# Aggregating from x with a scaled adjacency instead of from stored normalised rows

### What is the reference?

```python
def gnn(x, W1, W2, b):                       # called with W1 = W2 = adj
    A = einsum('od,bdn->bon', W1, x)
    C = einsum('od,bdn->bon', W2, x) + b[None, :, None]
    pre = A[:, :, None, :] + (C - A)[:, :, :, None]
    return max(relu(pre), axis=-1)           # one number per row

def ffn(x, gate_w, w1, w3, w2, sw1, sw3, sw2):   # 64 experts, the best 2 of each row, 512 slots
    scores = sigmoid(x @ gate_w.T)
    ...                                      # rows are put into the slots of their experts
    y = (silu(buf @ w1) * (buf @ w3)) @ w2   # per expert
    routed = sum over the 2 experts of y[slot] * weight
    shared = (silu(x @ sw1) * (x @ sw3)) @ sw2
    return shared + routed

x = x + gnn(layernorm(x), adj, adj, b)
x = x + ffn(layernorm(x), ...)
```

### Which lines change?

The aggregation now takes x itself. A layer norm multiplies a tile by one scale per row and adds one shift per row, and a row of the tile is summed over by the matmul; so the scales go into the adjacency (`adj_scaled`, one matrix per tile, made by ScalarE) and the shifts become one number per output row, made for all tiles by one matmul ahead of the second stage. Scales and shifts are kept from the first stage in `norm_all`. x is loaded once per group into the place of `xn_rows`, and ScalarE copies it from there into `res`; the second load of x is gone.

```diff
         # first stage, ScalarE
                         act.wait_ge(norm_step[q], 4 * (i + 1))
+                        act.activation(norm_all[:, 2 * i + q], norm[q][:], ACT.Copy).then_inc(norm_saved[q], 1)
         # first stage, GpSimd
                         wait_reuse(pool, ln_done[q], i, G)
+                        wait_reuse(pool, norm_saved[q], i, 1)
         # between the stages, TensorE, then VectorE
+                for q in range(2):
+                    pe.wait_ge(norm_saved[q], NG // 2)
+                pe.matmul(psP[:, 0:B], adjT[:], norm_all[:, :, 1, :], start=True, stop=True).then_inc(s_shift, 1)
+                dve.wait_ge(s_shift, 1)
+                dve.wait_ge(s_raw, 48)
+                dve.tensor_scalar(norm_all[:, :, 1, :], psP[:, 0:B].rearrange("p (g t) -> p g t", t=G),
+                                  bias[:, 0:1], None, ALU.add).then_inc(shift_done, 1)
         # third stage, SyncE (DMA)
-                def load_rows(i, q):
-                    row0 = (2 * i + q) * G * D
-                    wait_reuse(sp, gnn_done[q], i, G // 2)
-                    sp.dma_start(xn_rows[q], xn_dram[bass.ds(row0, G * D)].rearrange("(t d) n -> d t n", t=G))\
-                        .then_inc(xn_loaded[q], 16)
-                def load_residual(i, q):
+                def load_x(i, q):
                     tile0 = (2 * i + q) * G
-                    wait_reuse(sp, out_stored[q], i, 16)
-                    sp.dma_start(res[q][:], x[bass.ds(tile0, G)].rearrange("t d n -> d t n"))\
-                        .then_inc(res_loaded[q], 16)
+                    wait_reuse(sp, res_copied[q], i, 1)
+                    wait_reuse(sp, gnn_done[q], i, 1)
+                    sp.dma_start(x_rows[q], x[bass.ds(tile0, G)].rearrange("t d n -> d t n"))\
+                        .then_inc(xr_loaded[q], 16)
...
-                load_rows(1, 0)
+                load_x(1, 0)
                 def step(c):
                     i, q = c
                     store(i, q)
+                    if not isinstance(i, int) or 2 * i + q + 3 < NG:
+                        load_x(i + 1 + q, 1 - q)
                     if not isinstance(i, int) or i + 2 < NG // 2:
                         load(i + 2, q)
-                    if not isinstance(i, int) or 2 * i + q + 3 < NG:
-                        load_rows(i + 1 + q, 1 - q)
-                    if not isinstance(i, int) or i + 1 < NG // 2:
-                        load_residual(i + 1, q)
         # third stage, ScalarE, between the hidden copies of bb and the pair scaling of c
+                    if a:
+                        i, q = a
+                        wait_reuse(act, neigh_done[q], i, 2)
+                        act.activation(norm_now[q][:], norm_all[:, 2 * i + q], ACT.Copy).then_inc(adj_done[q], 1)
+                        wait_reuse(act, gnn_done[q], i, 1)
+                        act.wait_ge(adj_done[q], (G + 1) * i + 1)
+                        for t in range(G):
+                            act.activation(adj_scaled[q][:, t, :], adjT[:], ACT.Copy,
+                                           scale=norm_now[q][:, 0, t:t + 1]).then_inc(adj_done[q], 1)
+                    if bb:
+                        i, q = bb
+                        act.wait_ge(xr_loaded[q], 16 * (i + 1))
+                        wait_reuse(act, out_stored[q], i, 16)
+                        act.activation(res[q][:], x_rows[q], ACT.Copy).then_inc(res_copied[q], 1)
         # third stage, VectorE
-                        dve.tensor_scalar(neigh[q][:], neigh_max[q][:], bias[:, 0:1], 0.0, ALU.add, ALU.max)\
+                        dve.tensor_tensor(neigh_sum[q][:], neigh_max[q][:], norm_now[q][:, 1, :], ALU.add)\
+                            .then_inc(neigh_done[q], 1)
+                        dve.wait_ge(neigh_done[q], 2 * i + 1)
+                        wait_reuse(dve, first_done[q], i, G)
+                        dve.tensor_scalar(neigh[q][:], neigh_sum[q][:], 0.0, None, ALU.max)\
                             .then_inc(neigh_done[q], 1)
...
-                                dve.wait_ge(res_loaded[q], 16 * (i + 1))
+                                dve.wait_ge(res_copied[q], i + 1)
         # third stage, TensorE
-                        pe.wait_ge(xn_loaded[q], 16 * (i + 1))
+                        pe.wait_ge(xr_loaded[q], 16 * (i + 1))
                         wait_before(pe, gmax_done, bb, G // 2)
-                        for j in range(G // 2):
-                            pe.matmul(psA[j][:], adjT[:],
-                                      xn_rows[q][:, 2 * j:2 * j + 2, :].rearrange("p t n -> p (t n)"),
-                                      start=True, stop=True).then_inc(gnn_done[q], 1)
+                        for t in range(G):
+                            pe.wait_ge(adj_done[q], (G + 1) * i + t + 2)
+                            last = pe.matmul(psA[t // 2][:, t % 2 * N:(t % 2 + 1) * N], adj_scaled[q][:, t, :],
+                                             x_rows[q][:, t, :], start=True, stop=True)
+                        last.then_inc(gnn_done[q], 1)
```

More of the change, by code:

```diff
@@ L151, in build @@
         rec_all = sb("rec_all", [P, NG, REC], F32)
+        norm_all = sb("norm_all", [P, NG, 2, G], F32)
+        norm_now = sb2("norm_now", [P, 2, G], F32)
+        adj_scaled = sb2("adj_scaled", [P, G, P], F32)
         tok_all = sb("tok_all", [P, NG, 2, G], F32)
@@ L196, in build @@
         s_const = sem("s_const")
-        s_raw = [sem(f"s_raw{k}") for k in range(3)]
+        s_raw = sem("s_raw")
         s_wT = sem("s_wT")
@@ L202, in build @@
         norm_step = sem2("norm_step")
+        norm_saved = sem2("norm_saved")
+        s_shift = sem("s_shift")
+        shift_done = sem("shift_done")
         ln_done = sem2("ln_done")
@@ L283, in build @@
         tok_now = sb2("tok_now", [P, 2, G], F32)
-        xn_rows = [work_a[q][:, 2816:2816 + G * N].rearrange("p (t n) -> p t n", t=G) for q in range(2)]
+        x_rows = [work_a[q][:, 2816:2816 + G * N].rearrange("p (t n) -> p t n", t=G) for q in range(2)]
         neigh_max = sb2("neigh_max", [P, G], F32)
+        neigh_sum = sb2("neigh_sum", [P, G], F32)
         neigh = sb2("neigh", [P, G], F32)
@@ L289, in build @@
         x2_loaded = sem2("x2_loaded")
-        xn_loaded = sem2("xn_loaded")
+        xr_loaded = sem2("xr_loaded")
+        adj_done = sem2("adj_done")
         gnn_done = sem2("gnn_done")
@@ L309, in build @@
         res_done = sem2("res_done")
-        res_loaded = sem2("res_loaded")
+        res_copied = sem2("res_copied")
         out_stored = sem2("out_stored")
@@ L347, in _ @@
                 load(0, 1)
-                sp.dma_start(adj_raw[:], adj).then_inc(s_raw[0], 16)
-                sp.dma_start(gate_raw[:], gate_w).then_inc(s_raw[1], 16)
-                sp.dma_start(bias[:], b.rearrange("(d a) -> d a", a=1)).then_inc(s_raw[2], 16)
+                sp.dma_start(adj_raw[:], adj).then_inc(s_raw, 16)
+                sp.dma_start(gate_raw[:], gate_w).then_inc(s_raw, 16)
+                sp.dma_start(bias[:], b.rearrange("(d a) -> d a", a=1)).then_inc(s_raw, 16)
                 for k, w in enumerate((sw1, sw3)):
@@ L426, in store @@
                         .then_inc(out_stored[q], 16)
[L428 to L434, removed]
+                load_x(0, 0)
+                load_x(0, 1)
                 load(1, 0)
                 load(1, 1)
-                load_rows(1, 0)
+                load_x(1, 0)
                 def step(c):
@@ L681, in _ @@
                 run_stages(act, step, 3, E // 2)
+                act.wait_ge(shift_done, 1)
                 for q in range(2):
@@ L711, in step @@
                         act.activation(tok_now[q][:], tok_all[:, 2 * i + q], ACT.Copy).then_inc(tok_set[q], 1)
-                        act.wait_ge(neigh_done[q], i + 1)
+                        act.wait_ge(neigh_done[q], 2 * (i + 1))
                         act.wait_ge(tok_set[q], i + 1)
@@ L879, in step @@
                         for j in range(G // 2):
-                            dve.wait_ge(gnn_done[q], G // 2 * i + j + 1)
+                            dve.wait_ge(gnn_done[q], i + 1)
                             dve.reduce_max(neigh_max[q][:, 2 * j:2 * j + 2],
@@ L889, in step @@
                         dve.wait_ge(gmax_done[q], G // 2 * (i + 1))
+                        dve.wait_ge(adj_done[q], (G + 1) * i + 1)
+                        dve.tensor_tensor(neigh_sum[q][:], neigh_max[q][:], norm_now[q][:, 1, :], ALU.add)\
+                            .then_inc(neigh_done[q], 1)
+                        dve.wait_ge(neigh_done[q], 2 * i + 1)
                         wait_reuse(dve, first_done[q], i, G)
-                        dve.tensor_scalar(neigh[q][:], neigh_max[q][:], bias[:, 0:1], 0.0, ALU.add, ALU.max)\
+                        dve.tensor_scalar(neigh[q][:], neigh_sum[q][:], 0.0, None, ALU.max)\
                             .then_inc(neigh_done[q], 1)
@@ L921, in _ @@
                     dve.wait_ge(h_hi_done[q], E // 2)
```

(6 more changed lines are left out.)

### What does the profiler show before the change?

How to read it: one execution, slowest core, us unless ns; L and a number is a source line. 1 busy time by engine, 2 the same in 40 slices (tenths; PEclk the granted TensorE clock), 3 DMA queues, 4 the chain that set the end, 5 groups by cost and what they waited for, 6 DMA issues and landing times.

```text
span 965.5 us, 20205 instructions
## 1 busy us (share of the span) xinstructions
PE 856.5 (89%) x4793; PEld 688.4 (71%) x4809; DVE 767.7 (80%) x1900; ACT 612.6 (63%) x1734; POOL 723.5 (75%) x917
## 2 busy tenths in 40 slices
PE   5887887776499999999999989899999989999975
PEld 5555555553388888888888878688777868778764
DVE  3999999997567777777777767498899868887865
ACT  5888889985466676666667666455455535544542
POOL 4999999996677777677777674477777577777574
PEclk9999999998699999999999999999999989999988
DMA  6666666763378888778888876879999879999975
GB/s 199 227 224 223 233 238 220 245 230 117 100 243 270 272 268 262 261 249 266 271 276 268 270 240 217 308 246 306 287 326 306 274 256 304 314 307 306 292 239 169
DMA packets 156085, 244.49 MB, mean 253 GB/s; under 512 B 16096, under 2 KB 123040, under 8 KB 156064
## 3 DMA queue, kind: packets, MB, share of 16 engines
q1 hardware_dynamic: 131488, 177.11, 54.0%
q0 software_dynamic: 24576, 67.14, 23.9%
HBM read 160.30 MB, written 83.89 MB: 253 GB/s over the span
## 4 chain that ended last, share of the span: by engine, by line
POOL 33%; PE 28%; issue 19%; DMA 9%; ACT 7%; DVE 2%; POOLq 0%; SPq 0%; ACTq 0%; DVEq 0%
POOL work_a L565 21%; PE bank L274 19%; PE bank L995 6%; POOL xn L549 4%; ACT pos_junk L599 3%; DMA xn<-xn_rows,token_now 3%; POOL posdot L492 3%; DMA xn_columns<-work_b 2%; ACT xn L618 2%; DMA work_a<-slot_rows,slot_now 2%; POOL norm L505 1%; POOL seen L519 1%; PE bank L945 1%; POOL tagged L531 1%; POOL mask L515 1%
## 5 line engine op out<-in xcount | busy, mean ns | idle before, releaser
L565 POOL DMA_INDIRECT work_a<-slot_rows,slot_now x256 | 251.5, 982 | 111.1 <-issue 87.9
L549 POOL DMA_INDIRECT xn<-xn_rows,token_now x248 | 255.2, 1029 | 82.7 <-issue 78.2
L716 ACT ACTIVATE work_a<-work_a,neigh,tok_now 128x256 f32<-128x256 f32 x128 | 66.6, 590 | 90.5 <-DMA work_a<-slot_rows,slot_now 89.1
L761 DVE TENSOR_SCALAR work_a<-slot_iota,rec 128x512 bf16<-128x512 f16 x256 | 105.4, 472 | 10.2 <-ACT pos_junk L599 10.0
L839 DVE TENSOR_TENSOR work_b<-work_b,bank 128x512 f32<-128x512 f32 x64 | 44.1, 688 | 82.7 <-PE bank L274 45.0
L274 PE MATMUL bank<-xT_hi,w_hi 128*128 128x512 f32 x256 | 106.8, 417 | 0.5 <-issue 0.5
L274 PE MATMUL bank<-xT_hi,sw_hi 128*128 128x512 f32 x256 | 101.5, 396 | 3.0 <-DVE xT_lo L869 3.0
L274 PE MATMUL bank<-xT_hi,w_lo 128*128 128x512 f32 x256 | 100.9, 394 | 0.0
L274 PE MATMUL bank<-xT_lo,sw_hi 128*128 128x512 f32 x256 | 100.5, 392 | 0.0
L274 PE MATMUL bank<-xT_hi,sw_lo 128*128 128x512 f32 x256 | 100.4, 392 | 0.0
L274 PE MATMUL bank<-xT_lo,w_hi 128*128 128x512 f32 x256 | 99.9, 390 | 0.0
(11 more groups left out here) (123 smaller groups left out, 2367.8 us busy)
## 6 DMA issues: line engine op xcount, KB each, us to landing
slot_rows<-x_in SPq DMA_DIRECT2D x64, 512.0 KB, 4.2
work_a<-in_L_ffn_w_dram SPq DMA_DIRECT2D x192, 128.0 KB, 2.8
x_in<-in_x_dram SPq DMA_DIRECT2D x32, 512.0 KB, 3.8
xn_rows<-xn SPq DMA_DIRECT2D x32, 512.0 KB, 4.6
xn_columns<-work_b SPq DMA_DIRECT2D x32, 512.0 KB, 5.3
xn<-xn_columns SPq DMA_DIRECT2D x32, 512.0 KB, 5.8
work_a<-xn_rows SPq DMA_DIRECT2D x32, 512.0 KB, 7.7
res<-in_x_dram SPq DMA_DIRECT2D x32, 512.0 KB, 7.2
```

The source lines that it names most:

```text
L549: pool.indirect_dma_start(out=rows[q][:, s, :], out_offset=None, in_=xn_dram, in_offset=bass.IndirectOffsetOnAxis(ap=now[:, s:s + 1], axis ...
L565: pool.indirect_dma_start(out=pair_rows[q][:, k, :], out_offset=None, in_=y_dram, in_offset=bass.IndirectOffsetOnAxis(ap=slot_now[q][:, k: ...
L716: act.activation(pair_rows[q][:, TOPK * t, :], pair_rows[q][:, TOPK * t, :], ACT.Identity, bias=neigh[q][:, t:t + 1], scale=tok_now[q][:, ...
L761: dve.tensor_scalar(at_pos[q][:, k, :], slot_iota[:], rec[q][:, k:k + 1], None, ALU.is_equal)\
```

### What were the times without the change?

| What | Value |
|---|---|
| profiled execution, time | 967.21 us |
| profiled execution, span | 965.5 us |
| granted TensorE clock, mean | 0.972 |
| PE busy | 856.5 us (89%) |
| GpSimd (POOL) busy | 723.5 us (75%) |
| VectorE (DVE) busy | 767.7 us (80%) |
| ScalarE (ACT) busy | 612.6 us (63%) |
| HBM read / written | 160.30 MB / 83.89 MB |
| chain that ended last, largest shares | POOL 33%, PE 28%, issue 19%, DMA 9%, ACT 7% |

### Did it help?

The kernel needs nearly the same time, 0.43% more.

The changed kernel takes 968.2 us (median, 963.83 to 975.76) against 965.97 us before in the same comparison: a ratio of 1.0043, 95% interval 1.0024 to 1.0062. That is 4 us, or 0.4%, slower (0.0043 x 966 = 4.2 us; 2.3 to 6.0 us by the interval). The ratio is estimated from the fast runs alone and is not the quotient of the two medians, which lie 2.2 us apart. The profiled executions are single ones; that of the changed kernel, 963.83 us with a span of 962.0 us, is the shortest of its runs, so the traces show paces and waits and cannot show where the 0.4% lies.

A forecast was written before the change was run, and what follows sets the result against it. The prediction took GpSimd's gathers to bound the last third, with ScalarE's loop becoming about as long. It summed 966 + 8 (late gathers or stores) + 3 (first stage) = 977 us, range 957 to 1005.

The forecast's parts named there:

- GpSimd sets the pace: Last third of the kernel: GpSimd's gathers bound it, about 10.2 us per group of eight, untouched by the change.
- The removed load eases the queues, which GpSimd hardly waits for: Last third: 512 KB less load per group relieves DMA queues; GpSimd's idle time is 27.6 of 28.2 us own issue.
- The rival that part of GpSimd's stalls would vanish with the traffic: Last third: stores and gathers land sooner, ScalarE's loop stays below GpSimd's; about 960 us, no separate chance given.
- ScalarE's loop becomes about 9.9 us, without slack: Last third: 7.04 us plus added copies and scalings makes 9.9 us per group, about as long as GpSimd's loop.
- a late gather or store would no longer be absorbed: Last third: lateness now delays the loop, 0.25 us per group, 8 us over 32 groups.
- Some 3 us in the first stage: First stage: one more ScalarE copy, about 0.1 to 0.2 us per group, lengthens a chain through ScalarE.

### Why was the prediction off?

**The main cause of the outcome.** In the third stage GpSimd issues 256 gathers, one after the other, and the stage takes as long as that takes: 339.6 us from the first to the last start before the change, 335.8 us in the profiled execution after it. The change neither adds nor removes a gather, and GpSimd waits for no other engine: for VectorE, which frees its buffers, it waited 1.2 us in the whole stage before and 2.5 us after, and its other idle time within the stage is its own issue. Leaving out two of eight in the kernel before saved 21 us (946.38 against 967.64 us), which shows that they paced it; the change's removed load and its added ScalarE work both fall beside that path.

That GpSimd sets the pace was read rightly; the size was not. The prediction gave it as 10.2 us per group. The rows that it quotes say more: 74 gathers in 100 us are 10.8 us for eight, with a pause of 6.0 us in that stretch. Over the whole stage it is 10.65 us. Only without the two pauses is it near 10.2 us (10.3 in both kernels).

The Trainium skill, page "DMA: Bandwidth & Descriptors", section "SWDGE vs HWDGE vs iDMA", says that for a DMA issued from GpSimd a program on GpSimd computes the descriptors. The traces cannot show that program, but they fit it: the gather's instruction takes 0.947 us of GpSimd at the median, with 0.30 us of issue behind it, and neither number moved when the DMA share fell from 0.91 to 0.78.

**"The removed load eases the queues, which GpSimd hardly waits for": right.** With the row loads alone taken out of the kernel before, the DMA share of the third stage fell to 0.76 and the time was 1.0014 of before (0.9984 to 1.0043). The rival that part of GpSimd's stalls would vanish with the traffic falls with it: its two pauses were still there, 6.3 and 5.6 us from start to start (6.9 and 7.0 in the kernel before).

**"ScalarE's loop becomes about 9.9 us, without slack": right in size, wrong in what it costs.** With GpSimd and TensorE both relieved (two of eight gathers and one of three matmul passes left out) the changed kernel still needed 9.96 us per group, with ScalarE and VectorE waiting for each other once in every group. That the sum comes so close is in part luck: 9.2 of the 9.96 us are VectorE's own work, which the prediction took in only as a wait that it read off one group.

The step that failed is the next one: a late gather or store would no longer be absorbed, at 0.25 us per group, 8 us in all. ScalarE's added work alone, put into the kernel before, cost 3.8 us (0.0 to 7.5), and the changed kernel as a whole 4.2 us (2.3 to 6.0). A loop of 9.9 us beside gathers that need 10.65 on average has 0.7 us per group to catch up with; the prediction compared it with 10.2 us and called it no slack. Late gathers do delay ScalarE, by up to 4.5 us behind a pause, but nothing comes back on the gathers: GpSimd waited for VectorE for 0.6 us in the changed kernel between 640 and 950 us (1.2 before), and from the last gather's start to the end it is 11.4 us instead of 11.1. Nor did the store matter much: ScalarE's copy of x waited for it for 2.9 us in all.

**"Some 3 us in the first stage": wrong.** With that copy and its wait alone the kernel before took 0.9976 of its time (0.9941 to 1.0012), that is between 5.7 us less and 1.2 us more. The chain that ended last does pass through ScalarE there, but a copy of 8 columns per group did not lengthen it measurably.

**Not in the prediction: TensorE.** It was not counted as a pace of its own, though it stands 0.7 us behind the gathers: with two gathers left out it was busy 100.00 of 100 us in both kernels, at 9.92 us per group before and 10.02 after the change. Without the gathers' two pauses the distance is only 0.2 to 0.4 us. In the changed kernel with all its gathers TensorE was never idle from 800 to 900 us, where it caught up behind a pause. Its round grew by 0.10 us, which is hidden wherever the gathers are later. The aggregation in four pieces is not where it grew: that takes 1.73 us against 1.72, and the unchanged matmuls behind it 8.29 against 8.21.

So the sign and the pacing engine held and the sizes did not: 11 us were forecast, 4 were measured. What makes up the 4 us is open. ScalarE's work alone has the right size, but its interval reaches zero; TensorE's 0.10 us per group can add up to 3 us where it sets the pace; the two were not separated. VectorE's added small instruction (0.15 us per group) and the matmul for the shifts between the stages were not run alone. Single traces cannot decide it either: in the five with eight gathers per group (both kernels, and the kernel before with the load removed, with ScalarE's work added, and with the first stage's copy added) the first gather starts at 612.8 to 616.9 us and the gathers take 335.8 to 341.3 us, and in both the changed kernel lies inside or at the short end.

### What carries over to other kernels?

Before costing a change in a steady loop, write down the pace of every engine and of every ring of engines over one round, with its pauses and not only by its median instruction: here gathers 10.65, TensorE 9.92 (10.02 after the change) and, after the change, ScalarE with VectorE 9.96 us. Work that is moved, added or removed below the longest of them was worth next to nothing here, 0.4% for 16.8 MB of traffic less and 76 us more of an engine's time together; it counts only once the longest is cut, and then the next one lies close. Jitter on a loop that is shorter than the pace should be charged against the difference of the averages, not as if there were none.

### What did the runs show of the hardware that was not expected?

In each of the five traces with eight gathers per group GpSimd paused twice in the third stage, after 113 and after 225 gathers, with no releaser in the profile: gaps between starts of 3.5 to 7.6 us instead of 1.25. One of them in the timeline of the changed kernel:

```profile
759.40 0.94 POOL L562 DMA_INDIRECT work_a<-slot_rows,slot_now  x1 [0.30 <-issue]
765.12 0.94 POOL L562 DMA_INDIRECT work_a<-slot_rows,slot_now  x1 [4.78 <-issue]
```

The second stage has 256 gathers too, and pauses after the same counts, for 3.2 to 4.0 us of issue, in all eight traces. The first of them in the kernel before:

```profile
399.41 0.96 POOL L549 DMA_INDIRECT xn<-xn_rows,token_now  x1 [3.55 <-issue]
```

After the third stage's pause that is shown, VectorE and ScalarE wait for gathered rows (up to 4.8 us at once), the store of that group comes 13.4 us after the last one instead of 10, and the next 13.9 us. In the kernel before these are 15.6 and 11.2 us. With six gathers per group no such issue pause stands in the third stage (the longest is 0.3 us); GpSimd waits for VectorE there in every group, and a pause may hide in those waits. Its cause was not looked for. In the changed kernel TensorE afterwards runs without a break for some nine groups, as the chain that ended last shows (start, duration, what):

```profile
806.73 1.73 PE bank L1066 x8
808.46 8.29 PE bank L280 x48
816.75 1.73 PE bank L1066 x8
818.48 8.29 PE bank L280 x48
826.77 1.73 PE bank L1066 x8
```

That is 10.02 us per group, the pace that it kept throughout with six gathers: behind a pause the changed kernel is TensorE's for a while, and there the 0.10 us by which its round grew count.
